# GRU, layer norm and the last network's neighbour sums, block by block inside the edge MLP's loop

### What is the reference?

```python
x = _layernorm(x + L0(x, src, dst, edge_type_32))   # relational: sums by (node, relation), 32 weights
x = _layernorm(x + L1(x, edge_index))               # three GCN layers and a projection
# L2: an MLP on each edge, summed by destination, then a GRU
m = jnp.concatenate([x[src], x[dst], edge_attr], axis=-1)
m = jax.nn.relu(m @ W1.T + b1) @ W2.T + b2
aggr = jnp.zeros_like(x).at[dst].add(m)
gi = aggr @ W_ih.T + b_ih
gh = x @ W_hh.T + b_hh
i_r, i_z, i_n = jnp.split(gi, 3, axis=-1)
h_r, h_z, h_n = jnp.split(gh, 3, axis=-1)
r = jax.nn.sigmoid(i_r + h_r)
z = jax.nn.sigmoid(i_z + h_z)
n = jnp.tanh(i_n + r * h_n)
x = _layernorm(x + (1.0 - z) * n + z * x)
# L3: agg[row] = sum over edges of dinv[row] * dinv[col] * (x @ weight)[col], plus bias
x = _layernorm(x + L3(x, edge_index))
```

### Which lines change?

In the fast path of the kernel a new stage takes the place of the edge MLP and of all that came behind it. It goes over blocks of 33 tiles; while block i is worked off, the GRU, the layer norm and the splitting into two fp16 parts run for block i-1, in small steps between the tiles. After each pair of blocks their two parts are multiplied with their rows of the count matrix and added to a partial sum of all nodes, chunk by chunk, between the tiles of the next odd block. Behind the loop the last three blocks' products are added, projected, biased and layer-normed. W2 and the GRU's input weights are multiplied together ahead of the loop. The one-hot comparison is done for eleven tiles at once; the transposed one-hot has one PSUM bank where it had two. Counts are stored and loaded in chunks of four blocks, in one DMA for a chunk. The node rows are transposed in pairs of blocks. The choice between the dense way and the gathering one is made once, for the whole rest of the kernel.

```diff
-            for i in range(NB):
-                sp.wait_ge(kept, i * GROUP + GROUP)
-                sp.dma_start(counts[i], m.block_counts[:, i % 2, :, :].rearrange("p h n -> p (h n)")
-                             ).then_inc(stored[i % 2], 16)
+            for c in range(NC):
+                sp.wait_ge(kept, GROUP * min(PER * c + PER, NB))
+                words = PER * NB * P // 4 if c + 1 < NC else NB * P // 4
+                sp.dma_start(counts[c], m.ring_words[:, c % 2, 0:words]).then_inc(stored[c % 2], 16)
...
-            for t in range(blocks_of(c)):
-                sp.dma_start(m.ring[:, slot(k), t, :], counts[PER * c + t]).then_inc(s.arrived[slot(k)], 16)
+            words = PER * NB * P // 4 if c + 1 < NC else NB * P // 4
+            sp.dma_start(m.ring_words[:, slot(k), 0:words], counts[c]).then_inc(s.arrived[slot(k)], 16)
 
...
+def edge_mlp_and_tail(nc, m, a, p_table, q_table, main_counts, last_counts):
...
+        @block.scalar
+        def _(act):
...
+            def turn(i, odd, u):
+                g = i * RING0 + u
+                act.wait_ge(spread, g + 1)
+                wait(act, hidden, g - 1)
+                act.copy(turned_hot[:, (odd + u) % 2, :], m.ps[:, 2, 0:P]).then_inc(turned, 1)
+
+            def relu(i, odd, u):
+                g = i * RING0 + u
+                act.wait_ge(hidden, g + 1)
+                wait(act, summed, g - 1, ET)
+                act.activation(act_out[:, (odd + u) % 2, :], m.ps[:, 4 + (odd + u) % 2, 0:HID], ACT.Relu).then_inc(activated, 1)
+
+            def tail(b, u, sub, k):
+                if u == 10:
+                    wait(act, step, b * TAIL)
+                    act.nop(nofuse=True)
+                    act.activation(x_pair, m.xT_pairs[:, bass.ds(k * P, P)], ACT.Copy).then_inc(step, 1)
+                    act.wait_ge(added, 2 * ET if sub == 2 else ET + RING0 * (b + 1) + LATE)
+                    act.nop(nofuse=True)
+                    act.activation(sums, m.acc[:, bass.ds(b * P, P)], ACT.Copy).then_inc(step, 1)
+                if u == 13:
+                    act.wait_ge(step, b * TAIL + 5)
+                    act.activation(gates[:, 0:2 * D], gates[:, 0:2 * D], ACT.Sigmoid).then_inc(step, 1)
+                if u == 15:
+                    act.wait_ge(step, b * TAIL + 8)
+                    act.activation(fresh, fresh, ACT.Tanh).then_inc(step, 1)
+                if u == 18:
+                    act.wait_ge(step, b * TAIL + 13)
+                    act.activation(total_out, both, ACT.Copy, accum_out=total_of).then_inc(step, 1)
+                if u == 20:
+                    act.wait_ge(step, b * TAIL + 15)
+                    act.activation(total_out, both, ACT.Square, bias=less_mean, accum_out=squares).then_inc(step, 1)
+                if u == 22:
+                    act.wait_ge(step, b * TAIL + 18)
+                    act.activation(unit, spread_of, ACT.Sqrt).then_inc(step, 1)
+                if u == 24:
+                    act.wait_ge(step, b * TAIL + 21)
+                    if sub < 2:
+                        wait(act, t.multiplied, k * NC)
+                    act.nop(nofuse=True)
+                    act.activation(parts[:, sub, 0:D], m.x[:, bass.ds(b, 1), :].rearrange("p b d -> p (b d)"), ACT.Copy,
+                                   scale=m.dinv_s[:, 3, bass.ds(b, 1)]).then_inc(step, 1)
+                if u == 26:
+                    act.wait_ge(step, b * TAIL + 23)
+                    act.activation(parts[:, sub, D:2 * D], low_rest, ACT.Copy, scale=LOW).then_inc(step, 1)
+
+            def iteration(i, odd, k):
+                n, more = tiles_of(i), not (isinstance(i, int) and i == last)
+                for u in range(n):
+                    if more or u + 2 < n:
+                        turn(i, odd, u + 2)
+                    if more or u + 1 < n:
+                        relu(i, odd, u + 1)
+                    if u == 1 and k is not None:
+                        restage(i, 2)
+                    if more and u in (THIRD + 1, 2 * THIRD + 1):
+                        restage(i + 1, u // THIRD - 1)
+                    if k is not None:
+                        tail(i - 1, u, 1 - odd, k)
+
...
+        @block.gpsimd
+        def _(pool):
+            def gather(i):
+                for u in range(tiles_of(i)):
+                    if u % THIRD == 0:
+                        pool.wait_ge(staged, 3 * NB + 3 * i + u // THIRD + 1)
+                        pool.nop(nofuse=True)
+                    pool.indirect_dma_start(feat[:, u, :], None, p_table,
+                                            bass.IndirectOffsetOnAxis(ap=stage[:, u:u + 1], axis=0)
+                                            ).then_inc(landed[u], 16)
...
+        @block.sync
+        def _(sp):
+            def slices_of(k):
+                sp.dma_start(slices[:, 0:(NC - 1) * 2 * words].rearrange("p (c w) -> p c w", c=NC - 1),
+                             main_counts[:, :, bass.ds(2 * words * k, 2 * words)].rearrange("c p w -> p c w")
+                             ).then_inc(t.slices_landed, 16)
+                sp.dma_start(slices[:, (NC - 1) * 2 * words:(NC - 1) * 2 * words + 2 * P // 4],
+                             last_counts[:, bass.ds(2 * P // 4 * k, 2 * P // 4)]).then_inc(t.slices_landed, 16)
+
+            def iteration(i, odd, k):
+                for u in range(tiles_of(i)):
+                    if u % THIRD == 0:
+                        bases = load(sp, i * RING0 + u, min(THIRD, tiles_of(i) - u))
+                    wait(sp, hidden, i * RING0 + u + 1 - THIRD)
+                    sp.dma_start(window_q[:, u % THIRD, :], q_table[bass.ds(bases[u % THIRD], P), :]
+                                 ).then_inc(fetched[u % THIRD], 16)
+                    if k is not None and u == 2 and not odd:
+                        wait(sp, t.multiplied, k * NC)
+                        slices_of(k)
+
+            sp.dma_start(w2_rows, a["w2_rows"]).then_inc(t.weights_landed, 16)
+            sp.dma_start(b2_column, a["b2_column"]).then_inc(t.weights_landed, 16)
+            sp.dma_start(own_gates[:, 0:2 * D], a["whh"][:, 0:2 * D]).then_inc(t.weights_landed, 16)
+            sp.dma_start(own_gates[:, 3 * D:4 * D], a["whh"][:, 2 * D:3 * D]).then_inc(t.weights_landed, 16)
+            pairs_of(sp, iteration)
+            sp.dma_start(slices_last[:, 0:(NC - 1) * words].rearrange("p (c w) -> p c w", c=NC - 1),
+                         main_counts[:, :, last * words:(last + 1) * words].rearrange("c p w -> p c w")
+                         ).then_inc(t.weights_landed, 16)
+            sp.dma_start(slices_last[:, (NC - 1) * words:(NC - 1) * words + P // 4],
+                         last_counts[:, last * P // 4:(last + 1) * P // 4]).then_inc(t.weights_landed, 16)
+
...
+            def new_gates_of(b, sub):
+                pe.wait_ge(step, b * TAIL + 2)
+                if isinstance(b, int) and b == 0:
+                    pe.wait_ge(t.weights_made, 5)
+                nc.tensor.matmul(new_gates, sums, sum_gates, start=True, stop=False)
+                own = own_gates if sub != 1 else m.wgru[D:P, :]
+                nc.tensor.matmul(new_gates, x_pair[sub % 2 * D:sub % 2 * D + D, :], own, start=False, stop=True).then_inc(step, 1)
+
+            def partial_of(k, c):
+
+                if c == 0:
+                    pe.wait_ge(step, 2 * k * TAIL)
+                    pe.wait_ge(t.slices_landed, 32 * k)
+                pe.wait_ge(t.added, NC * (k - 1) + c + 1)
+                pe.nop(nofuse=True)
+                n = blocks_of(c)
+                for sub in range(2):
+                    p = nc.tensor.matmul(m.ps[:, 6, 0:n * P], parts[:, sub, :], slice_of(c, sub), start=sub == 0, stop=sub == 1)
+                p.then_inc(t.multiplied, 1)
+
+            def iteration(i, odd, k):
+                n, more = tiles_of(i), not (isinstance(i, int) and i == last)
+                for u in range(n):
+                    if more or u + 2 < n:
+                        turn(i, odd, u + 2)
+                    if more or u + 1 < n:
+                        hide(i, odd, u + 1)
+                    total(i, odd, u)
+                    if k is not None:
+                        if u == 11:
+                            new_gates_of(i - 1, 1 - odd)
+                        if odd and not (isinstance(k, int) and k == 0):
+                            for c in chunk_at(u):
+                                partial_of(k, c)
+
+            def project(c):
+                pe.wait_ge(t.added, NC * (PAIRS - 1) + c + 2)
+                if c >= 2:
+                    pe.wait_ge(t.scaled, c - 1)
+                for b in range(blocks_of(c)):
+                    rows = nc.tensor.matmul(m.ps[:, c % 2, b * D:(b + 1) * D], tots[:, c % 2, b * P:(b + 1) * P], m.ww[:, 3, :],
+                                            start=True, stop=True)
+                rows.then_inc(t.projected, 1)
+
...
+            for c in range(NC):
+                n = blocks_of(c)
```

(225 more changed lines are left out.)

238 lines of the change are left out of this document (207 added, 31 removed).

### Where does the old version spend its time?

How to read it: one execution, slowest core, us unless ns; L and a number is a source line. 1 busy time by engine, 2 the same in 40 slices (tenths; PEclk the granted TensorE clock), 3 DMA queues, 4 the chain that set the end, 5 groups by cost and what they waited for, 6 DMA issues and landing times. The chain is left out here.

```text
span 5166.1 us, 108909 instructions
## 1 busy us (share of the span) xinstructions
PE 3799.5 (74%) x21963; PEld 2643.0 (51%) x21963; DVE 3046.8 (59%) x8667; ACT 2337.3 (45%) x6164; POOL 3109.4 (60%) x3284
## 2 busy tenths in 40 slices
PE   4666666666666666659995888888888888888847
PEld 1333333333333333335554776677666776666723
DVE  4777777777777777731114566666666666666552
ACT  4566666666666666621101444444444444444320
POOL 4377777777777777700000777777777777777400
PEclk9755555555555555569996999999999999999978
DMA  9511121111112111147651333333333333333234
GB/s 326 203 45 45 45 51 45 45 45 45 45 45 51 45 45 45 45 177 278 271 218 59 104 105 105 105 105 104 105 105 105 104 105 105 105 104 104 63 151 168
DMA packets 405234, 538.43 MB, mean 104 GB/s; under 512 B 90540, under 2 KB 313836, under 8 KB 398620
## 3 DMA queue, kind: packets, MB, share of 16 engines
q1 hardware_dynamic: 299980, 374.56, 20.9%
q0 software_dynamic: 105168, 162.77, 14.1%
HBM read 438.19 MB, written 98.81 MB: 104 GB/s over the span
## 5 line engine op out<-in xcount | busy, mean ns | idle before, releaser
L1167 POOL DMA_INDIRECT store<-p_table,store x1612 | 1536.0, 953 | 1118.4 <-ACT store L1126 629.2
L643 POOL DMA_INDIRECT store<-rel_table,store x1612 | 1520.8, 943 | 553.2 <-issue 491.0
L667 PE MATMUL ps<-store 128*65 128x128 f32 x3224 | 1076.3, 442 | 540.1 <-DMA store<-rel_table,store 332.0
L1198 PE MATMUL ps<-arena,ident 128*128 128x128 f32 x3224 | 776.2, 325 | 378.2 <-DVE arena L1238 351.3
L667 PEld LDWEIGHTS ps<-store 128*65 128x65 f32 x3224 | 491.2, 212 | 949.1 <-DVE arena L717 649.7
L1139 ACT ACTIVATE arena<-ps 128x128 f32<-128x128 f32 x1612 | 446.6, 277 | 1118.5 <-PE ps L1201 1056.0
L1247 DVE TENSOR_TENSOR arena<-arena,ps 128x128 f32 x1612 | 464.5, 288 | 643.7 <-PE ps L1208 335.3
L1198 PEld LDWEIGHTS ps<-arena,ident 128*128 128x128 f32 x3224 | 521.8, 203 | 606.3 <-DVE arena L1238 565.4
L609 ACT CAST arena<-ps 128x392 fp8e4<-128x392 f32 x784 | 801.7, 1023 | 0.0
L717 DVE TENSOR_TENSOR arena<-arena,ps 65x128 f32 x1612 | 451.6, 280 | 536.2 <-PE ps L667 459.1
L607 ACT ACTIVATE arena<-ps,less 128x392 bf16<-128x392 f32 x784 | 460.2, 587 | 620.9 <-PE ps L658 608.9
(11 more groups left out here) (170 smaller groups left out, 2832.3 us busy)
## 6 DMA issues: line engine op xcount, KB each, us to landing
arena<-counts SPq DMA_DIRECT2D x196, 784.0 KB, 7.3
arena<-q_table SPq DMA_DIRECT2D x1612, 64.0 KB
rel_table<-arena SPq DMA_DIRECT2D x49, 1024.0 KB, 5.9
counts<-arena SPq DMA_DIRECT2D x49, 784.0 KB, 3.4
store<-rel_table,store POOLq DMA_INDIRECT x1612, 2.5
store<-p_table,store POOLq DMA_INDIRECT x1612, 2.6
arena<-in_xT SPq DMA_DIRECT2D x2, 1568.0 KB, 20.4
p_table<-arena SPq DMA_DIRECT2D x1, 3136.0 KB
```

Source lines behind the costliest of these rows:

```text
L643: pool.indirect_dma_start(feat[:, u, 0:D], None, table, bass.IndirectOffsetOnAxis(ap=stage[:, u:u + 1], axis=0)).then_inc(landed[u], 16)
L667: nc.tensor.matmul(m.ps[0:D + 1, u % 3, 0:P], feat[:, u, :], onehot[:, u, :], start=True, stop=True).then_inc(summed, 1)
L1167: pool.indirect_dma_start(m.feat[:, u, :], None, table, bass.IndirectOffsetOnAxis(ap=m.stage[:, u:u + 1], axis=0)).then_inc(landed[u], 16)
L1198: nc.tensor.matmul(m.ps[:, 4 + u % 2, 0:HID], m.ident[:], act_in[:, u % 2, :], start=True, stop=False)
```

### How fast was the old version?

| | us | share of the span |
|---|---|---|
| median of 3 runs | 5181.18 | |
| profiled execution: its own time | 5167.91 | |
| span of its profile | 5166.1 | |
| TensorE busy | 3799.5 | 74% |
| VectorE busy | 3046.8 | 59% |
| ScalarE busy | 2337.3 | 45% |
| GpSimd busy | 3109.4 | 60% |
| mean granted TensorE clock | 0.751 | |

### What happened to the run time?

Run time went down by 1.6%.

The kernel changed took 5095.94 us (median of 4 runs, 5093.63 to 5104.73) where the one before took 5180.73 us in the same comparison: a ratio of 0.9842, 95% interval 0.983 to 0.9855. That is 85 us less; 181 us had been forecast.

The account below looks back on a forecast made before the run. GpSimd's gathers were taken to pace the edge loop, 41.4 us a block, with TensorE under that at 37.2. Sum: 5181 - 225 (end) + 7 (start) + 37 (stalls) = 5000 us, range 4940 to 5100 us.

Parts of the forecast that it names:

- What leaves the end: Behind the edge loop: of 303 us after the last addition, 78 us stay, so 225 us leave.
- The start of the loop: Ahead of the first gather: weights made there cost about 13 us, 24 fewer transposes give back 6; summed as +7.
- Chunked counts: In the dense layers: counts in chunks change nothing while TensorE sets the pace there.
- GpSimd as the loop's pace: Edge loop: GpSimd's gathers set the pace, waiting for nobody, 1.254 us a tile, 41.4 us a block of 33.
- TensorE's share: Edge loop, per block: 33.6 us of its own plus gate and neighbour products, 37.2 us, under GpSimd's 41.4.
- The loop's growth: Edge loop: stalls exceed the slack by 0.75 us a block, adding 37 us in all.
- the slack: Edge loop, per block: 4.2 us left for stalls between TensorE's 37.2 us and GpSimd's 41.4 us.
- The stalls I named: Edge loop: table loads, some twenty steps with in-order engines waiting, and eleven-tile comparisons; together 0.75 us a block past slack.
- Table loads, the first that I named: ScalarE in the edge loop: two table loads of 1.28 us in each block, named among the real stalls.
- The long comparisons: VectorE in the edge loop: eleven-tile comparisons, cheaper than 0.299 us for each tile, but VectorE is away longer.
- The products were foreseen at 2.7 us of TensorE a block: Edge loop on TensorE: thirteen neighbour products of 0.21 us a block, counted within its 37.2 us.
- The slower outcome that I had described: Edge loop: small steps hold up the two-tile pipeline over 9 us a block, 230 us or more, about 5220 us; chance 0.04.

### Why was the prediction right on the tail and wrong on the loop?

The forecast was 5000 us, 181 less than before, and 85 less were measured. The time lies inside the stated range, close to its upper end, but the gain is less than half of the one forecast. The loop over the edge tiles goes through blocks of 33 tiles; 22 passes of it do a pair of blocks each.

What leaves the end. I had forecast that of 303 us behind the loop 78 would stay. 68.1 stayed: last block's chain 9 us for 15 forecast, products, projections and bias 24 for 29, layer norm and store 35, as forecast. Right, by 10 us on the careful side.

The start of the loop. I had added 7 us: 13 for weights made ahead of the first gather, less 6 for fewer transposes; neither was worked out from a row. The first gather came 4.8 us earlier instead. Between the last product that makes the gather tables and the first gather lay 26.5 us before and 41.6 after, 15 more, near the 13. But the transposes, projections and table products ahead of that took 96.1 us before and 78.4 after, 18 less where I had 6. I had not foreseen the larger part of it, 10 us: the products that make the gather tables took 21.1 us before and 10.7 after, both at a granted clock of 1.00.

Chunked counts. I had said that they change nothing while TensorE sets the dense layers' pace. The products with the count matrix started between 2276.8 and 2708.7 us before and between 2276.1 and 2706.5 after, 1.5 us less. No gain or loss to speak of shows; the chunks were not tried alone.

GpSimd as the loop's pace, 1.254 us a tile. Right before the change, and right again with the loop written out on VectorE: 481 gathers in 600 us. TensorE's share was on the careful side: 34.5 us busy for a block there, for 37.2 forecast, although one neighbour product took 0.31 us and not 0.21.

The loop's growth is the step that failed: "I expect them to go somewhat past the slack, by 0.75 us a block, 37 us". It grew by 163 us, from 2031.7 to 2194.9. The stalls I named did not go past the slack at all: with every table load, step, product and long comparison in place but the loop written out on TensorE, ScalarE, VectorE and SyncE, it took 2018.8 us, 13 less than before the change. Table loads, the first that I named, are worth some 11 us of the whole kernel (5084.7 us in one run with the functions that need them replaced), no more than its own four runs lie apart. The long comparisons, 1.62 us for eleven tiles where single ones took 0.3 us each, were still cheaper (0.15 us a tile), and in straight code the register loads behind them leave VectorE idle no more than 1.6 us. The rows for those parts in the profile after:

```profile
L1626 DVE TENSOR_TENSOR arena<-ps,local 128x1408 f32<-128x1408 f32 x39 | 63.1, 1618 | 0.0
L1695 DVE TENSOR_TENSOR arena<-arena,ps 128x512 f32<-128x512 f32 (+1 forms) x86 | 56.3, 655 | 1.4 <-issue 1.4
L1573 PE MATMUL ps<-arena,los 128*128 128x512 fp8e4 (+1 forms) x172 | 53.3, 394 | 34.4 <-DVE arena L1695 34.0
L1435 ACT ACT_TABLE_LOAD x14 | 18.0, 1283 | 0.3
L1447 ACT ACT_TABLE_LOAD x13 | 16.7, 1283 | 0.2
```

What I left out was the jump back to the top of the loop. The body grew from 26 tiles to 66. In the kernel before, no instructions were brought in during 600 us of the loop; now 0.66 MB are, and after a jump VectorE stands idle about 2 us, then 4.7, with TensorE waiting 4.2 us of it and at half its clock for the next tiles. The main cause of the missing gain is that jump on VectorE: with the loop written out on VectorE alone and the other engines' code as it was, the kernel took 4918.4 us in place of 5095.9, 177.5 us less, and 8.1 us for each of 22 jumps; written out on TensorE, ScalarE and SyncE too it took 4917.1. As GpSimd sets the pace again without the jump, 8.1 us is what a jump costs above that pace, and its full price may be more. Eleven register loads, exposed after the jump, are with their address computations 3.0 us of the 8.1 (67 us less with them left out and the jump kept); half the jumps cost about half (81 us less with two pairs in a pass).

The rest of the 8.1 us, some 5 us, is the wait for code and its echo in the pipeline. That it is the fetch is argued, not shown: from the traffic of the code's queue, five packets of about 8 KB in the 12 us around one jump and none in the 14 us of straight code behind it, and from the contrast with the body of before, whose idle time after the jump, 3.0 us, was no longer than the one in its middle. Traffic alone is not the cost: with the loop written out on four engines 1.03 MB of code came in in 600 us, and GpSimd waited for nobody. No run had a long body whose code stayed in place. The Trainium skill, page "Runtime: NRT & Kernel Launch", section "Instruction fetch mechanics", says that each engine streams its code in 16 KiB blocks in order, and that a taken branch to a place outside what it holds forces a fetch before it can go on. The trace agrees so far: no code came in for the body of 26 tiles, about 100 KB a pass for that of 66, and two waits of 2.1 us on VectorE stay when the register loads are gone. It doesn't show which packet a wait ended with.

The products were foreseen at 2.7 us of TensorE a block, and measured 4.0. Their additions on VectorE, 0.66 us each and 13 for a pair, stood in no term of the sum, and TensorE waits 34.0 us of 600 for them. They matter too: without products and additions the kernel took 4941.9 us in one run, as the jump then nearly fits under GpSimd's pace. A pair had room for the products or for the jump, not for both.

That the change made the kernel faster, and by less than it removed behind the loop, was right. One term of 8 us a pair, 178 us, was missing from my sum. That the time came within 96 us of the forecast all the same is in part luck, as smaller errors went the other way: the 37 us for stalls were not paid, the loop at GpSimd's pace came out 13 us shorter than before, the start 12 us and the end 10 us better than forecast. The slower outcome that I had described, the small steps holding up the pipeline by over 9 us a block, did not happen either: without the jump those steps cost nothing above GpSimd's pace. And its time was summed wrongly: 5181 - 225 + 7 + 230 makes 5193 us, not 5220.

### What carries over to other kernels?

When work is moved into a loop, count what the longer body itself costs: watch the instruction queues of the profile, and compare the stretch after the jump with the same stretch in straight code, here 22.5 us against 14.9. If one engine paces the loop and the others have slack, extra work is free up to that slack and costs beyond it, so a jump that cost little where the products were left out cost 178 us with them. Register loads that stood first in the body were exposed after each jump, 3.0 us a pass here; in straight code, behind a long operation, they left at most 1.6 us of idle time.

### What did the runs show of the hardware?

Writing the loop out on one engine alone was enough: TensorE, ScalarE and SyncE kept their jumps, ScalarE with idle times up to 2.9 us, and the kernel took 1.4 us more than with the loop written out on those three as well. With VectorE's loop written out, its longest idle time without a releaser in 600 us of the loop was 1.6 us: straight code came in almost unseen.

While VectorE stood idle for 4.7 us after a jump, TensorE was busy 0.05 us of the four from 3320 to 3324; its granted clock was 0.50 in them and in the four that followed, and its two-pass products took 0.63 us there in place of 0.39.

By an estimate, a load of a register from SBUF cost 0.23 us on VectorE (thirteen in the 3.0 us of idle time before the change).

The products that make the gather tables, 98 records in the trace, have operands of 64 partitions. Before, these all lay in the same half of the 128 partitions; after, they alternate between the halves from block to block, and the whole took 10.7 us in place of 21.1, while one record lasted 0.38 us in both: neighbours overlap more. No run changed that alone.
